# Expert rows in 208 tiles for 224: sixteen tiles with two experts in two column groups, and a third accumulator

### What is the reference?

```python
x = x + attention(layernorm(x))                       # x: 2 x 2048 x 256, T = 4096 tokens
xf = layernorm(x).reshape(T, 256)
scores = sigmoid(xf @ w_router)                       # 32 experts
# the 4 best of 8 groups, then the 6 best experts of those: topk_idx, topk_w
g = einsum("th,ehm->etm", xf, gate_w)                 # M = 176
u = einsum("th,ehm->etm", xf, up_w)
eo = einsum("etm,emh->eth", silu(g) * u, down_w)
routed = einsum("te,eth->th", combine, eo)            # combine: topk_w at topk_idx
shared = silu(xf @ sh_gate_w) * (xf @ sh_up_w) @ sh_down_w
out = x + routed + shared                             # everything in float32
```

### What was edited?

The rows of an expert are counted in halves of 64. The tile list has 192 plain tiles of one expert and 16 tiles that hold a half of each of two experts (or two halves of one): 208 tiles, 26 rounds. In each of the first 16 rounds tile 4 is such a mixed tile. For it SyncE copies the second expert's gate, up and main down weights and both experts' down rests inside SBUF, and loads the rows in two halves and the second half's token numbers; TensorE does gate, up and down for rows 0 to 63 and 64 to 127 in two column groups, with different weights. The second half is added to a third accumulator by an indirect DMA of its own. That accumulator is filled with zeros during phase A, and summed as well at the end. The lists have more steps on VectorE, and are turned later in phase B.

```diff
-NTILES = (T * TOPK + E * (P - 1)) // P
-NT = -(-NTILES // UNROLL) * UNROLL
+MIXED, MIX_AT = E // 2, 4
+PLAIN = T * TOPK // P
+NT = PLAIN + MIXED
+OTHERS = 6
+ACCS = 3
...
+                sp.dma_start(acc_d[2][bass.ds(i * (T // NSPAN), T // NSPAN), :].rearrange("(t p) d -> p t d", p=P),
+                             bc(zeros[:], 1, T // NSPAN // P)).then_inc(zeroed, 16)
...
+        s2 = [wd[:].rearrange("p e k d -> p (e k d)")[:, 4 * D * k:4 * D * (k + 1)].rearrange("p (t d) -> p t d", t=4)
+              for k in range(NBLK)]
+        other_gu = xs[0][:].rearrange("p k t -> p (k t)")[:, 0:KD * WIDE].rearrange("p (k c) -> p k c", k=KD)
+        other_main = xs[0][:].rearrange("p k t -> p (k t)")[:, KD * WIDE:KD * WIDE + D]
...
+                def other_expert(r, first):                      # SyncE
+
+                    e = sp.value_load(flat[0:1, bass.ds(HALF_EXPERTS_AT + 1 + 2 * r, 1)], min_val=0, max_val=E - 1)
+                    if not first:
+                        apart(sp, ye_ready[0], use(r - 1, MIX_AT) + 1, passed)
+                    sp.dma_start(other_gu, wgu[:, bass.ds(e, 1), :, :].rearrange("p o k c -> p (o k) c"))\
+                      .then_inc(half_loaded, 16)
+                    sp.dma_start(other_main, wd[:, bass.ds(e, 1), 0, :].rearrange("p o d -> p (o d)"))\
+                      .then_inc(half_loaded, 16)
+                    first_e = sp.value_load(flat[0:1, bass.ds(HALF_EXPERTS_AT + 2 * r, 1)], min_val=0, max_val=E - 1)
+                    for dst, of in zip(half_rests, (first_e, e)):
+                        sp.dma_start(dst, wd[0:MR, bass.ds(of, 1), 1, :].rearrange("p o d -> p (o d)"))\
+                          .then_inc(half_loaded, 16)
+
+                def one_round(r, first, mixed):
                     for s in range(SLOTS if first else 0, UNROLL):
+                        z = s % SLOTS
+                        if mixed and s == (SLOTS if first else 2):
+                            other_expert(r, first)
+                        if mixed and s == MIX_AT:
+                            rows = [sp.value_load(flat[0:1, bass.ds(HALF_ROWS_AT + h + 2 * r, 1)], min_val=0,
+                                                  max_val=NROWS - P) for h in range(2)]
+                            apart(sp, h_made[s % 2], use(*off(r, s, -SLOTS)) + 1, passed)
+                            sp.dma_start(xe[z][0:HALF, :], rows_d[bass.ds(rows[0], HALF), :]).then_inc(row_loaded[z], 16)
+                            sp.dma_start(xe[z][HALF:P, :], rows_d[bass.ds(rows[1], HALF), :]).then_inc(half_loaded, 16)
+                            if not first:
+                                apart(sp, half_added, 16 * r, passed)
+                            sp.dma_start(other_token[:], rows_d[bass.ds(rows[1], HALF), D - 1:ROW].bitcast(U32))\
+                              .then_inc(half_loaded, 16)
+                            continue
...
-                    for n, dst in enumerate((s0, s1)):
+                    for n, dst in enumerate((s0, s1, s2)):
                         sp.dma_start(dst[k], rows_of(acc_d[n], k)).then_inc(sums_loaded[k % SUMS], 16)
...
+                        if mixed and s == MIX_AT:                # GpSimd
+                            pool.indirect_dma_start(
+                                acc_d[s % 2][:, :],
+                                bass.IndirectOffsetOnAxis(ap=token[s][0:HALF], axis=0),
+                                ye[z][0:HALF], None, compute_op=ALU.add).then_inc(added[z], 16)
...
+                            apart(pool, half_loaded, 16 * OTHERS * (r + 1), passed)
+                            pool.indirect_dma_start(
+                                acc_d[2][:, :],
+                                bass.IndirectOffsetOnAxis(ap=other_token[:, 1:2], axis=0),
+                                ye[z][HALF:P], None, compute_op=ALU.add).then_inc(half_added, 16)
+                            continue
...
+                    nc.vector.tensor_tensor(s0[k], s0[k], s1[k], ALU.add).then_inc(accs_added, 1)
+                    dve.wait_ge(accs_added, k + 1 + max(0, k - (NBLK - LATE)))
+                    return nc.vector.tensor_tensor(s0[k], s0[k], s2[k], ALU.add)
...
                     pe.wait_ge(row_loaded[z], loads(s) * (held(r, s) + 1))
+                    if mixed:
+                        pe.wait_ge(half_loaded, 16 * OTHERS * (r + 1))
...
+                    if mixed:                                    # gate_up
+                        for k in range(KD):
+                            nc.tensor.matmul(pb[0:HALF, 2 + p, 0:WIDE], xeT[p][:, k, 0:HALF],
+                                             wgu[:, bass.ds(e, 1), k, :].rearrange("p o c -> p (o c)"),
+                                             start=(k == 0), stop=(k == KD - 1), skip_group_check=True)
+                            ins = nc.tensor.matmul(pb[HALF:P, 2 + p, 0:WIDE], xeT[p][:, k, HALF:P], other_gu[:, k, :],
+                                                   start=(k == 0), stop=(k == KD - 1), skip_group_check=True)
...
-                one_round(0, True)
-                with sp.Fori(1, ROUNDS) as r:
-                    one_round(r, False)
+                one_round(0, True, True)
+                with sp.Fori(1, MIXED) as r:
+                    one_round(r, False, True)
+                with sp.Fori(MIXED, ROUNDS) as r:
+                    one_round(r, False, False)
```

More of the change, by code:

```diff
@@ L36 @@
 NROWS = E * REGION + P
-NTILES = (T * TOPK + E * (P - 1)) // P
 UNROLL = 8
 SLOTS = 4
-NT = -(-NTILES // UNROLL) * UNROLL
+MIXED, MIX_AT = E // 2, 4
+PLAIN = T * TOPK // P
+NT = PLAIN + MIXED
+assert NT % UNROLL == 0 and 2 * P * PLAIN + 2 * P * MIXED >= 2 * (T * TOPK + E * (HALF - 1))
+ROWS_AT, EXPERTS_AT, HALF_ROWS_AT, HALF_EXPERTS_AT = 0, NT, 2 * NT, 2 * NT + 2 * MIXED
+LISTED = 2 * NT + 4 * MIXED
+OTHERS = 6
 WIDE = 2 * M + 1
@@ L74, in moe_block_kernel @@
     x2nT_d = nc.dram_tensor("x2nT_d", [P, KD, T], F32)
-    acc_d = [nc.dram_tensor(f"acc{n}_d", [T + P, D], F32) for n in range(2)]
+    acc_d = [nc.dram_tensor(f"acc{n}_d", [T + P, D], F32) for n in range(ACCS)]
     with ExitStack() as ctx:
@@ L449, in _ @@
             sp.wait_ge(consts_made, 1)
-            for n in range(2):
+            for n in range(ACCS):
                 sp.dma_start(acc_d[n][T:T + P, :], zeros[:]).then_inc(zeroed, 16)
@@ L1162, in phase_b @@
         wd = t1("wd", [P, E, 2, D])
-        jj_i = t1("jj_i", [P, 2], I32)
-        jj = t1("jj", [P, 2])
-        jj_rows = t1("jj_rows", [P, 2])
+        jj_i = t1("jj_i", [P, 3], I32)
+        pos_i = t1("pos_i", [P, 3], I32)
+        jj = t1("jj", [P, 4])
+        odd = t1("odd", [P, 1])
         cnt = t1("cnt", [P, E + 1])
[L1167 to L1170, removed]
-        onesE = t1("onesE", [P, E])
[L1172 to L1178, removed]
+        halves_i = t1("halves_i", [P, E], I32)
+        part_n = t1("part_n", [P, E], I32)
+        fulls_of = t1("fulls_of", [P, E])
+        ends = t1("ends", [P, 2, E])
+        half_at = t1("half_at", [P, E + 1])
+        steps = t1("steps", [P, 2, E])
+        onesE = t1("onesE", [P, E])
+        more = t1("more", [P, 1])
+        before = t1("before", [P, 4, E])
+        expert = t1("expert", [P, 4])
+        tile_at = t1("tile_at", [P, 4])
+        inside = t1("inside", [P, 4])
+        table = t1("table", [P, 6])
+        spill = t1("spill", [P, 2])
+        table_i = t1("table_i", [1, 512], I32)
         xe = [g["route"]["xp"][0][s // ST][:, s % ST, :] for s in range(SLOTS)]
@@ L1395, in _ @@
                 take_output(*before_it(i, s))
-                for n in range(1, 3):
-                    hidden(i, s, n)
                 if (i, s) == EARLY[2]:
-                    read_table()
+                    count_halves()
+                hidden(i, s, 1)
+                if (i, s) == EARLY[2]:
+                    make_table()
+                hidden(i, s, 2)
+            read_table()
             for n in range(3):
@@ L1444, in _ @@
                 gate_up(i, s, 1)
-                gate_up(i, s, 2)
[L1446 to L1450, removed]
+                if (i, s) == EARLY[3]:
+                    pe.wait_ge(table_made, 1)
+                    for n, at, few in ((0, ROWS_AT, P), (1, ROWS_AT + P, NT - P), (2, EXPERTS_AT, P),
+                                       (3, EXPERTS_AT + P, NT - P), (4, HALF_ROWS_AT, 2 * MIXED),
+                                       (5, HALF_EXPERTS_AT, 2 * MIXED)):
+                        ins = nc.tensor.matmul(pb[0:1, 7, at:at + few], table[:, n:n + 1], ident[:, 0:few],
+                                               start=True, stop=True)
+                    ins.then_inc(table_turned, 1)
+                gate_up(i, s, 2)
             i, s = EARLY[-1]
@@ L1457, in phase_b @@
         shared.close()
-        late = dict(early=EARLY[-2:], hs_last=hs_last, ys=ys, ys_made=ys_made, xs=xs, xs_loaded=xs_loaded, gate_ready=gate_ready, sig_made=sig_made, sgu_made=sgu_made,
```

(92 more changed lines are left out.)

108 lines of the change are left out of this document (75 added, 33 removed).

### What does the profiler show before the change?

One profiled execution on the slowest core, in us unless ns is written; L12 is line 12 of the kernel. 1 busy time (PEld: TensorE's weight loads), 2 busy tenths in 40 slices (PEclk: granted clock), 3 DMA queues, 4 the chain that ended last, 5 costly groups with the idle time before them and its releaser, 6 DMA issues.

```text
span 1054.7 us, 24300 instructions
## 1 busy us (share of the span) xinstructions
PE 1015.6 (96%) x6140; PEld 687.8 (65%) x6141; DVE 567.9 (54%) x1858; ACT 389.5 (37%) x1018; POOL 542.5 (51%) x448
## 2 busy tenths in 40 slices
PE   7999999999999879999999999999999999999997
PEld 6776776767777536566666666666666666666644
DVE  3557676576765655344554544445545454545445
ACT  2444535445354221123343333333333334333310
POOL 2000637356373557416666666666666666666620
PEclk9999999999999999999999999999999999999999
DMA  8223637366373568747667677666677777776679
GB/s 243 62 67 99 200 107 221 119 178 200 104 219 99 182 198 232 221 128 117 121 118 119 119 120 120 118 122 116 119 121 122 118 119 120 119 120 119 98 189 329
DMA packets 147457, 151.93 MB, mean 144 GB/s; under 512 B 15360, under 2 KB 139232, under 8 KB 147424
## 3 DMA queue, kind: packets, MB, share of 16 engines
q0 software_dynamic: 41472, 54.65, 31.0%
q1 hardware_dynamic: 98624, 89.95, 29.3%
q10 hardware_dynamic: 7328, 6.90, 2.5%
HBM read 75.44 MB, written 76.01 MB: 144 GB/s over the span
## 4 chain that ended last, share of the span: by engine, by line
PE 55%; DMA 1%; DVE 1%; issue 0%; SPq 0%; ACT 0%; DVEq 0%
PE banks L1764 25%; PE banks L1773 9%; PE banks L1778 6%; PE banks L1752 6%; PE banks L1790 3%; PE banks L1808 3%; PE banks L1823 2%; DMA acc_d<-ys 0%; DMA wd<-in_L_ffn_down_w 0%; DMA xp<-rows_d 0%; DVE ys L1688 0%; PE banks L1781 0%; SPq L1533 0%; DVE wgu L1706 0%; DVE wgu L1724 0%
## 5 line engine op out<-in xcount | busy, mean ns | idle before, releaser
L1605 POOL DMA_INDIRECT acc_d<-ye,token x224 | 349.2, 1559 | 223.9 <-DMA acc_d<-ye,token 98.3
L259 POOL DMA_INDIRECT rows_d<-xp,slots x192 | 186.2, 970 | 236.5 <-issue 155.1
L1764 PE MATMUL banks<-wgu,xeT 128*128 x896 | 304.3, 462 | 0.0
L1764 PEld LDWEIGHTS banks<-wgu,xeT 128*128 128x128 f32 x896 | 153.5, 191 | 48.6 <-issue 0.2
L1669 DVE COPY token<-xp 128x1 uint32<-128x1 uint32 x224 | 34.5, 154 | 261.4 <-ACT sg L1634 261.4
L1619 ACT ACTIVATE xeT<-banks 128x256 f32<-128x256 f32 x224 | 85.8, 383 | 159.3 <-PE banks L1752 154.5
L1634 ACT ACTIVATE sg<-banks 128x177 f32<-128x177 f32 x224 | 71.5, 319 | 182.7 <-PE banks L1764 182.7
L1773 PE MATMUL banks<-wd,hT 128*128 x448 | 134.1, 381 | 0.0
L948 PE MATMUL banks<-xnT,wqk 128*128 128x256 f32 x512 | 118.0, 382 | 0.0
L1674 DVE SCALAR_TENSOR_TENSOR hp<-hg,sg,banks 128x176 f32<-128x176 f32 x336 | 103.1, 335 | 8.0
L948 PEld LDWEIGHTS banks<-xnT,wqk 128*128 128x128 f32 x512 | 95.1, 190 | 16.8 <-issue 5.2
(11 more groups left out here) (208 smaller groups left out, 1155.8 us busy)
## 6 DMA issues: line engine op xcount, KB each, us to landing
xp<-rows_d SPq DMA_DIRECT2D x224, 128.5 KB
wgu<-acc_d SPq DMA_DIRECT2D x16, 512.0 KB, 8.4
wgu<-in_L_ffn_gate_w SPq DMA_DIRECT2D x16, 352.0 KB
wgu<-in_L_ffn_up_w SPq DMA_DIRECT2D x16, 352.0 KB
wd<-in_L_ffn_down_w SPq DMA_DIRECT2D x112, 48.0 KB
rows_d<-pad_row SPq DMA_DIRECT2D x8, 514.0 KB, 10.1
xt<-in_L_attn_x SPq DMA_DIRECT2D x16, 256.0 KB, 3.5
xr<-in_L_attn_x SPq DMA_DIRECT2D x16, 256.0 KB, 3.7
```

The lines of the kernel that those rows point to most:

```text
L259: pool.indirect_dma_start(R["rows_d"][:, :], bass.IndirectOffsetOnAxis(ap=R["slots"][:, p, b * ST + t, k:k + 1], axis=0), R["xp"][p][b][:, ...
L1605: pool.indirect_dma_start(acc_d[s % 2][:, :], bass.IndirectOffsetOnAxis(ap=token[s][:], axis=0), ye[z][:], None, compute_op=ALU.add).then_ ...
L1764: ins = nc.tensor.matmul(pb[:, 2 + p, 0:WIDE], xeT[p][:, k, :], wgu[:, bass.ds(e, 1), k, :].rearrange("p o c -> p (o c)"), start=(k == 0), ...
```

### How fast was the old version?

| what | value |
|---|---|
| time, median of three | 1062.38 us |
| the profiled execution's own time | 1056.76 us |
| its span | 1054.7 us |
| TensorE (PE) busy | 1015.6 us (96%) |
| VectorE, ScalarE, GpSimd busy | 567.9, 389.5, 542.5 us |
| DMA over the span | 151.93 MB, 144 GB/s |
| granted TensorE clock | 0.997 |
| line 1764 (gate and up), TensorE busy | 304.3 us, 896 matmuls |
| line 1605 (add to the accumulators), on GpSimd | 349.2 us, 224 times |

### What did the forecast say?

TensorE, busy without a gap in the routed stage, was taken to set the pace. Tiles saved, mixed tiles' matmuls, row-load stalls and the end summed to 1062 - 38 + 5 + 34 + 7 = 1070 us, range 1043 to 1090.

### Faster or slower?

The kernel now needs 9.6% more time.

The kernel takes 1163.89 us after the change (1161.63 to 1164.43, four runs) for 1061.41 us before (1060.18 to 1063.01, four runs): a ratio of 1.096, with an interval of 1.094 to 1.098. The profiled execution's span is 1162.7 us for 1054.7 us, 108.0 us more. The forecast was 1070 us with a range of 1043 to 1090: the direction is right, the size far off.

What follows compares the result with a forecast made beforehand.

Steps and rivals of the forecast that it cites:

- Sixteen tiles fewer save 38.4 us: Routed stage: TensorE sets the pace at 2.40 us a tile, so sixteen tiles fewer save 38.4 us.
- Column groups run side by side, 0.3 us a mixed tile: Mixed tile's doubled matmuls on TensorE: column groups overlap, costing 0.3 us more a mixed tile, 5 us in all.
- TensorE stands still 2 to 2.5 us, in sixteen rounds 32 to 40 us: Stall for row 2, if a load needs 2.5 of its 4.3 us; taken as 34 us, nothing hiding it.
- the sum of what makes the row load behind the copies late, 4.3 us: SyncE ahead of row 2: 3.1 us of copies and reads, about 0.5 hidden, plus 1.7 us queue; 4.3 us late.
- The copies' transfer, 1.7 us in the queue: DMA queue ahead of row 2: the copies, 0.59 MB, take 1.7 us there.
- The end costs 7 us: Last stage, DMA engines full: third accumulator adds 4.19 MB, 12.5 us, of which 7 us show.

### Why was the prediction wrong?

The main cause of the 102 us is SyncE's line of work ahead of a row load. Sixteen rounds of eight tiles have a mixed tile, which holds rows of two experts. In fifteen of them SyncE waits for the last mixed tile's down product and then issues four copies of weights; the row load behind them comes some 6 us late, TensorE stands still for 4.2 us and runs at 1.2 GHz for most of the next tile. In the first round, without that wait, TensorE stands still 5.8 us for the mixed tile's own loads behind the copies. With the same copies and the same wait on ScalarE's line the kernel took 1085.7 us for 1163.9 us, and the stall and the low clock behind it were gone: 78 us.

- **Sixteen tiles fewer save 38.4 us: right.** The two rounds of eight tiles that fell away took 2 x 19.2 us, and behind the mixed rounds a pair of tiles still takes 4.80 us (912.81 to 917.65 to 922.45, 4.84 and 4.80).
- **Column groups run side by side, 0.3 us a mixed tile: right in kind, 1.2 us in size.** Gate and up of the two halves start within 10 ns of each other and take 0.3 us a step (TensorE's work from one tile's transpose to the next) more than a plain tile's; down takes 0.2 us more. The rests, the products with the last 48 rows of the down weights, cost 0.6 us: before, two plain rests on different rows of the array ran together, and now the two halves' rests run first and the other tile's rest behind them (0.65 and 0.70 us). At 0.9 us more than forecast a round this is 14 us. The Trainium skill ("TensorE: Matmul & The Clock Gate", Part 3, Packing small matmuls — row/col tiling) has matmuls at different places of the array run at the same time; the trace agrees for the two halves.
- **"TensorE stands still 2 to 2.5 us, in sixteen rounds 32 to 40 us": here it failed.** The failing step is the sum of what makes the row load behind the copies late, 4.3 us (2.6 us for issues and register reads and 1.7 us for the copies in the queue). The wait was left out of it: the copies' targets are free only with the last mixed tile's down product, so the first copy came 3.1 us after the load before it, and 0.95 us after it where the wait was taken away. SyncE's own time was under-sized too: copies inside SBUF took 0.52 to 0.59 us to issue, not 0.34, and from the first copy to the row load it was 4.6 us. In all the row load was issued 6.3 us later behind the load before it than in the kernel before (8.0 us for 1.75), and TensorE stood still for 4.2 us. With the wait taken away and the copies kept, the load was issued 4.3 us later and the stall was 2.2 us. Both are the forecast's values, but by luck: the 1.7 us in the queue, which did not show, had made up for the issue time that was too short. Even so the kernel took 1123 us (one run).
- **The copies' transfer, 1.7 us in the queue: it did not show.** The row load landed 2.2 us after its issue right behind the copies, and no sooner with the copies off its queue (2.5 us) or left out (2.4 us, both medians). And with the copies on ScalarE's line the DMA engines were busier (share 0.70 for 0.58) while the row stall was gone. The Trainium skill ("DMA: Bandwidth & Descriptors", Issuing engines are not separate DMA queues) says that a second issuing engine saves only the time in which a sequencer issues, "which is usually small relative to the DMA itself". The two runs agree with the first part; here that time, with the wait in it and the clock behind it, was 78 us of the kernel, which is not small.
- **The clock was left out.** After 4.18 us of standing still the granted clock was 0.50, which is 1.2 GHz, and the next tile's step took 5.19 us instead of 2.68. Over the sixteen rounds that is 37 us. After each of the fifteen standstills of 4.08 to 4.40 us the clock fell; in the run with the copies but without the wait it fell after seven of fifteen of 1.99 to 2.38 us. What decides between them stays open. The Trainium skill ("TensorE: Matmul & The Clock Gate", Part 1: The HAM clock gate) says that "the default state is throttled, and activity releases the throttle"; the trace agrees: 0.50 behind the standstill, and 1.00 two steps of work later.
- **Wait and copies multiply rather than add.** With the wait alone the kernel took 1088 us, with neither 1086, with the copies alone 1123 (one run each), with both 1164: 2 and 37 us more than with neither, 78 together. The load has some slack, and the wait alone uses up no more than that: TensorE waited 0.35 us a round for rows. Only together do they make a stall that brings the clock down every time.
- **A second wait was missed behind the first.** One buffer for the second half's token numbers ties their load to the end of the last round's second scatter, which adds the second half to its accumulator. In the kernel as changed the large stall hid it; with the copies moved it held TensorE 1.5 us a round, and a second buffer gave 16.5 us (1085.7 to 1069.2 us).
- **A wait behind the mixed rounds was missed too.** VectorE there waits until the last second half has been added, TensorE stands still for 3.3 us, and the round took 24.5 us instead of 19.2: 5.3 us once. In the variants of the kernel that round took 24.4 to 25.7 us. No run takes this wait away.
- **The end costs 7 us: under-sized.** It is 12.1 us (59.8 for 47.7). Leaving out the third accumulator's sum (with the waits for rows and for token numbers already out of the way) gave 8.3 us. In program order the sums, which wait for loads, stand ahead of the hidden part of the shared expert's last block on VectorE. TensorE waits 8.7 us for that part, where without the third sum it waited 2.5 and before the change 2.2. Some 3.4 us more are matmuls at a lower clock: the last down product took 7.07 us instead of 5.43, and the first two groups of the stage 5.6 instead of 3.8 us. Without the third sum both stayed slow (7.1 and 5.6 us), so it isn't the sum that slows them; why the clock fell there and not in the kernel before stays open.
- **The longer lists of tiles, forecast at nothing: the routed stage starts 2.9 us later.** A wait of TensorE for VectorE of 2.0 us at 427 us, while the lists are made, is part of it. The variants of the kernel have the same lists and start 1.7 to 4.7 us later than the one profile before. No run takes the lists alone, so that they are the cause is not shown.

The terms as they were: -38.4 + 127.0 (the sixteen rounds with a mixed tile, 7.9 us each) + 5.3 + 12.1 + 2.9 = +108.9 us, for 108.0 us between the two spans. With the waits for rows and for token numbers out of the way and nothing left out of the computation the kernel is still 0.9% slower than before: sixteen rounds of 21.2 us for 19.2 us give back 32 of the 38 us, and the wait behind them (5.2 us), the longer end (11.7 us) and the later start (3.9 us) more than the rest, by the profiles.

### What carries over to other kernels?

Before work is added to an engine that only issues transfers, write down for one round what it does in order, with each wait and what releases it, and compare the issue time of the next load that a full engine needs with the time it has: a stream of small issues is a resource like any other. A buffer that is used once a round ties the next round to the end of the last use; look at how late in the round that use ends. And price a stall together with the clock that it costs behind it.

### What did the runs show of the hardware?

- A copy inside SBUF took SyncE 0.52 to 0.62 us to issue, no less for 48 KB than for 353 KB (ScalarE's medians: 0.52 and 0.57 us), where the row loads from DRAM took 0.34 to 0.37 us. The half rows from DRAM took 0.47 to 0.57 us to issue, so the place of the data alone is not what sets it; what does stays open.
- In rounds of the same kind TensorE's clock fell from 2.4 GHz towards 1.2 GHz after all fifteen standstills of 4.08 to 4.40 us, and after seven of fifteen of 1.99 to 2.38 us.
- A row load of 128.5 KB landed 2.10 to 2.22 us after its issue, right behind 0.59 MB of copies on the same queue; without copies on that queue the median was 2.4 to 2.5 us.
